# States by halves of the channels in a Mamba and feed-forward kernel: scans and products of 1024 over two states, B kept for the batch, new set-up and order

### Which function is being tuned?

```python
def step(h, inp):                       # for 16 states N, 256 inner channels
    dt_t, u_t, B_t, C_t = inp
    A_bar = jnp.exp(dt_t[..., None] * A)
    h = A_bar * h + dt_t[..., None] * B_t[:, None, :] * u_t[..., None]
    y = jnp.sum(h * C_t[:, None, :], axis=-1)
    return (h, y)
...
xz = _layernorm(x, norm_w, norm_b) @ W_in
x_ssm, z = jnp.split(xz, 2, axis=-1)
x_conv = _silu(conv4(x_ssm) + conv_b)
dt_low, B_mat, C_mat = jnp.split(x_conv @ W_x, [64, 80], axis=-1)
delta = jax.nn.softplus(dt_low @ W_dt + b_dt)
y = _selective_scan(x_conv, delta, -jnp.exp(A_log), B_mat, C_mat, D) * _silu(z)
mamba = x + y @ W_out
...
h = jax.nn.silu(_tlin(x, w1_w, w1_s)) * _tlin(x, w2_w, w2_s)
h = jax.nn.gelu(_tlin(h, h1_w, h1_s), approximate=False)
h = jax.nn.gelu(_tlin(h, h2_w, h2_s), approximate=False)
ffn = _tlin(h, w3_w, w3_s)
...
x = x + _layernorm(mamba(_layernorm(x)))
x = x + _layernorm(ffn(_layernorm(x)))
```

### Which lines change?

- A unit of work is now two states of one half of the channels (16 units a batch, the first half's 8 first). Two decays of 512 go side by side into a PSUM tile of two banks; there are two such tiles. One scan and one product of 1024 run over both. So that the scan starts again at the second state, `cut_decays` sets delta's first position to 1e18 once du is made, and the rates are kept at or below -1e-15, which makes the decay there 0.
- GpSimd's input is still 1024 wide, now one half by two states. `state` has 6 slots of 1024 in place of 8.
- y has one PSUM bank, used by one half after the other; the gate of the first half comes in the middle of the batch.
- B's eight groups have a slot each and are loaded once a batch; C is loaded twice a batch, for either half, in two slots (16 DMAs in place of 8).
- Set-up: loads are split over two queues in early ones, weights and late ones; the first step waits only for the early ones, and the weights are split in the second step.
- The order of all streams is new. ScalarE gets explicit table loads (`exp_table`) ahead of decays. Layers three and four of the feed-forward network of a batch move into the next step.

```diff
 SQUARE_SCALE, SQUARE_BIAS, SERIES_REST = 3.0 ** -0.5, -0.75 * 3.0 ** -0.5, 13.0 / 16.0
-H_SLOTS = 8
+H_SLOTS = 6
 B_GROUP = 2
-B_SLOTS = 2
-B_GROUPS = NS // B_GROUP
-CHUNKS = NS * DC
-RING = 3
+C_SLOTS = 2
+PAIRS = NS // B_GROUP
+UNITS = PAIRS * DC
+RING = 2
...
         du = sb("du", [P, 2, DC, SEQ])
-        state = sb("state", [P, H_SLOTS, DC, SEQ])
-        b_wide = sb("b_wide", [P, B_SLOTS, B_GROUP, SEQ])
-        c_wide = sb("c_wide", [P, B_SLOTS, B_GROUP, SEQ])
+        state = sb("state", [P, H_SLOTS, B_GROUP, SEQ])
+        b_wide = sb("b_wide", [P, PAIRS, B_GROUP, SEQ])
+        c_wide = sb("c_wide", [P, C_SLOTS, B_GROUP, SEQ])
...
-        y_ps = [ctx.enter_context(nc.psum_tensor(f"y{c}", [P, TT, P], F32)) for c in range(DC)]
-        ring = [ctx.enter_context(nc.psum_tensor(f"ring{k}", [P, SEQ], F32)) for k in range(RING)]
+        y_ps = ctx.enter_context(nc.psum_tensor("y", [P, TT, P], F32))
+        ring = [ctx.enter_context(nc.psum_tensor(f"ring{k}", [P, B_GROUP, SEQ], F32)) for k in range(RING)]
...
         dve_passed, pool_passed, sp_passed = sem("dve_passed"), sem("pool_passed"), sem("sp_passed")
-        loads = [(ident[:, :], ident_d), (nw[:, :], norm_w), (nb[:, :], norm_b),
...
         first = state[:, :, :, :].rearrange("p s c t -> p (s c t)")
         stage = {"h2": first[:, 0:HC * HID], "w1": first[:, HC * HID:(HC + 1) * HID], "w2": first[:, (HC + 1) * HID:(HC + 2) * HID]}
         stage = {n: t.rearrange("p (k d) -> p k d", k=split_shapes[n][1]) for n, t in stage.items()}
...
+        early = [(ident[:, :], ident_d), (nw[:, :], norm_w), (nb[:, :], norm_b),
+                 (du[:, 0, :, :].rearrange("p c t -> p (c t)"), conv_w_d.partition_broadcast(P)), (du[:, 1, 0, 0:DI], w_ssm_d),
+                 (w_z[:, :], w_z_d), (cb[:, :], conv_b), (w_x[:, :, :], w_x_d), (w_dt[:, :], w_dt_d), (bdt[:, :], b_dt),
+                 (skip[:, :], skip_d)]
+        weights = [(a_neg[:, :, :], a_log_d), (stage["h2"], h2_d), (stage["w1"], w1_d), (stage["w2"], w2_d)]
+        late = [(w_out[:, :, :], w_out_d), (h1[:, :, :], h1_d), (w3[:, :, :], w3_d), (s1[:, :], s1_d), (s2[:, :], s2_d),
+                (hs1[:, :], hs1_d), (hs2[:, :], hs2_d), (s3[:, :], s3_d)]
+        EARLY, WEIGHTS, LATE = 16 * len(early), 16 * len(weights), 16 * len(late)
+        SETUP = 3
...
-                    wait(sp, input_ready, b * NS + (g - B_SLOTS + 1) * B_GROUP)
+                    wait(sp, input_ready, (b - 1) * UNITS + PAIRS + g + 1)
                     stand(sp, sp_passed)
                     rows = bc_rows[s.slot(ahead), 0, g * B_GROUP:(g + 1) * B_GROUP, :]
-                    sp.dma_start(b_wide[:, g % B_SLOTS, :, :], rows.partition_broadcast(P)).then_inc(b_loaded[g % B_SLOTS], 16)
...
+            def c_groups(s, ahead, units):
+                if not s.has(ahead):
+                    return
+                b = s.i + ahead
+                for k in units:
+                    if k == 0:
                         sp.wait_ge(rows_stored, (b + 1) * 16)
                         stand(sp, sp_passed)
-                    wait(sp, prod_ready, b * CHUNKS + (g - B_SLOTS + 1) * B_GROUP * DC)
+                    wait(sp, prod_ready, b * UNITS + k - C_SLOTS + 1)
                     stand(sp, sp_passed)
+                    g = k % PAIRS
                     rows = bc_rows[s.slot(ahead), 1, g * B_GROUP:(g + 1) * B_GROUP, :]
-                    sp.dma_start(c_wide[:, g % B_SLOTS, :, :], rows.partition_broadcast(P)).then_inc(c_loaded[g % B_SLOTS], 16)
+                    sp.dma_start(c_wide[:, k % C_SLOTS, :, :], rows.partition_broadcast(P)).then_inc(c_loaded[k % C_SLOTS], 16)
...
             def step(s):
...
+                b_groups(s, 0, [7])
+                c_groups(s, -1, [15])
+                c_groups(s, 0, range(0, 3))
                 store_out(s, -3)
+                c_groups(s, 0, range(3, 6))
+                load_residual(s, 0)
+                load_x(s, 2)
+                c_groups(s, 0, [6])
+                store_rows(s, 1)
+                c_groups(s, 0, [7])
+                b_groups(s, 1, [0])
+                c_groups(s, 0, [8, 9])
+                b_groups(s, 1, [1])
+                c_groups(s, 0, [10])
+                b_groups(s, 1, [2])
+                c_groups(s, 0, [11])
+                b_groups(s, 1, [3, 4])
+                c_groups(s, 0, [12])
+                b_groups(s, 1, [5])
+                c_groups(s, 0, [13])
+                b_groups(s, 1, [6])
+                c_groups(s, 0, [14])
             sp.dma_start(x_in[:, :, :], x_of[0, 0]).then_inc(x_loaded, 16)
...
+            for to, source in early:
...
+                    k, j = divmod(q, B_GROUP)
+                    c, n = k // PAIRS, k % PAIRS * B_GROUP + j
                     act.wait_ge(delta_ready, b + 1)
-                    wait(act, prod_ready, ring_wait(b, q))
-                    nc.scalar.activation(ring[q % RING][:, :], delta[:, s.slot(ahead), c, :], ACT.Exp,
+                    wait(act, prod_ready, b * UNITS + k - RING + 1)
+                    nc.scalar.activation(ring[k % RING][:, j, :], delta[:, s.slot(ahead), c, :], ACT.Exp,
                                          scale=a_neg[:, c, n:n + 1]).then_inc(decay_ready, 1)
...
+            def weights_upper():
+                act.wait_ge(weights_loaded, WEIGHTS)
+                for n in stage:
+                    nc.scalar.activation(hi[n][:, :, :], stage[n], ACT.Copy).then_inc(w_hi, 1)
+                exp_table()
+                nc.scalar.activation(a_neg[:, :, :], a_neg[:, :, :], ACT.Exp).then_inc(a_exp, 1)
             def step(s):
...
+                if s.fixed and s.i == -AHEAD + 1:
+                    weights_upper()
+                if s.fixed and s.i == 0:
+                    act.wait_ge(a_ready, 1)
+                    act.wait_ge(late_loaded, LATE)
                 decays(s, -1, [30])
...
+                gated_rows(s, -1, [0])
                 normed_rows(s, 1)
                 decays(s, -1, [31])
+                skips(s, 0, [1])
+                decays(s, 0, [0, 1])
+                second_gelus(s, -2, [0, 1])
+                exp_table()
+                decays(s, 0, [2, 3])
+                gated_rows(s, -1, [1])
+                decays(s, 0, [4, 5])
+                second_gelus(s, -2, [2])
+                exp_table()
+                decays(s, 0, [6, 7])
+                second_gelus(s, -2, [3])
+                exp_table()
+                decays(s, 0, [8, 9])
+                o1_normed(s, -1)
+                decays(s, 0, [10])
                 result(s, -2)
...
+                decays(s, 0, [11])
+                x_conv_silus(s, 1, [0, 1])
                 z_silus(s, 1, [0])
...
+                exp_table()
+                decays(s, 0, [12, 13])
+                copy_x_dbl(s, 1)
+                upper_rows(s, -1)
+                decays(s, 0, [14])
+                softplus_abs(s, 1, [0])
+                decays(s, 0, [15])
+                softplus_relu(s, 1, [0])
+                gates(s, -1, [0, 1])
+                exp_table()
+                decays(s, 0, range(16, 20))
                 z_silus(s, 1, [1])
...
+                finish(s, -2)
+                gates(s, -1, [2, 3])
+                exp_table()
+                decays(s, 0, [20])
+                softplus_abs(s, 1, [1])
+                decays(s, 0, [21])
+                softplus_exp(s, 1)
+                softplus_square(s, 1)
+                decays(s, 0, [22])
                 skips(s, 1, [0])
...
+                decays(s, 0, [23])
+                softplus_log(s, 1)
+                softplus_relu(s, 1, [1])
+                decays(s, 0, [24, 25])
                 first_gelus(s, -1, [0])
                 first_gelus_upper(s, -1, [0])
...
                 first_gelus(s, -1, [1])
                 first_gelus_upper(s, -1, [1])
+                exp_table()
+                decays(s, 0, [26, 27])
                 first_gelus(s, -1, [2])
                 first_gelus_upper(s, -1, [2])
...
                 first_gelus(s, -1, [3])
                 first_gelus_upper(s, -1, [3])
...
+                exp_table()
+                decays(s, 0, [28, 29])
+            for to, source in weights:
+                act.dma_start(to, source).then_inc(weights_loaded, 16)
+            for to, source in late:
+                act.dma_start(to, source).then_inc(late_loaded, 16)
+            act.wait_ge(early_loaded, EARLY)
             act.wait_ge(setup_done, SETUP)
             all_steps(act, step)
...
                 b = s.i + ahead
-                for n in units:
-                    g, k = n // B_GROUP, n % B_GROUP
+                for k in units:
+                    c, g = divmod(k, PAIRS)
                     pool.wait_ge(du_ready, b + 1)
-                    pool.wait_ge(b_loaded[g % B_SLOTS], (b * (B_GROUPS // B_SLOTS) + g // B_SLOTS + 1) * 16)
-                    wait(pool, y_added, b * NS + n - H_SLOTS + 1)
```

(195 more changed lines are left out.)

221 lines of the change are left out of this document (42 added, 179 removed).

### Where does the old version spend its time?

One profiled execution on the slowest core, in us unless ns is written; L12 is line 12 of the kernel. 1 busy time (PEld: TensorE's weight loads), 2 busy tenths in 40 slices (PEclk: granted clock), 3 DMA queues, 4 the chain that ended last, 5 costly groups with the idle time before them and its releaser, 6 DMA issues. The chain is left out here.

```text
span 1389.9 us, 18855 instructions
## 1 busy us (share of the span) xinstructions
PE 1087.3 (78%) x4673; PEld 696.8 (50%) x4673; DVE 1177.9 (85%) x1754; ACT 1107.7 (80%) x1481; POOL 932.7 (67%) x855
## 2 busy tenths in 40 slices
PE   0646887888888888988788898888879888886856
PEld 0334555554646555454645555454545546464533
DVE  1299898998999999899999998998998999899820
ACT  1555898988798898889889897988888898987732
POOL 3376767868686767858676784867677586857422
PEclk9875999999999999999999999999999999998978
DMA  3243332424243342433333242334324242433200
GB/s 124 70 152 124 121 109 91 162 77 146 91 137 110 126 133 66 156 103 110 132 121 115 89 148 91 121 116 136 101 103 140 84 140 97 129 120 125 68 0 17
DMA packets 66323, 152.95 MB, mean 110 GB/s; under 512 B 6896, under 2 KB 32176, under 8 KB 65968
## 3 DMA queue, kind: packets, MB, share of 16 engines
q1 hardware_dynamic: 66224, 151.93, 33.3%
HBM read 146.67 MB, written 5.24 MB: 109 GB/s over the span
## 5 line engine op out<-in xcount | busy, mean ns | idle before, releaser
L607 POOL TENSOR_TENSOR state<-du,b_wide 128x1024 f32<-128x1024 f32 x256 | 598.6, 2369 | 203.6 <-DVE du L865 176.8
L767 DVE TENSOR_TENSOR_SCAN ring<-ring,state 128x512 f32<-128x512 f32 x512 | 615.4, 1220 | 66.9 <-ACT ring L332 61.4
L332 ACT ACTIVATE ring<-delta,a_neg 128x512 f32<-128x512 f32 x512 | 340.4, 683 | 61.4 <-DVE state L780 58.3
L780 DVE TENSOR_TENSOR state<-ring,c_wide 128x512 f32<-128x512 f32 x512 | 343.2, 682 | 5.1
L989 PE MATMUL y<-ident,state 128*128 128x128 f32 x2048 | 269.9, 287 | 33.3 <-DVE state L780 33.3
L989 PEld LDWEIGHTS y<-ident,state 128*128 128x128 f32 x2048 | 248.2, 149 | 77.3 <-DVE state L780 53.7
L1004 PE MATMUL work<-hid_a,h 128*128 128x512 f32 x512 | 247.2, 640 | 15.9 <-DVE hid_a L876 15.9
L332 ACT ACT_TABLE_LOAD x136 | 174.5, 1283 | 9.4 <-DVE state L780 7.0
L1004 PEld LDWEIGHTS work<-hid_a,h 128*128 128x128 f32 x512 | 103.7, 205 | 151.3 <-issue 128.6
L715 POOL TENSOR_TENSOR hid_b_lo<-whole,hid_b_hi 128x512 fp32r<-128x512 f32 x64 | 81.2, 1269 | 76.6 <-ACT whole L510 45.4
L1027 PE MATMUL work<-hid_b_hi,h_hi 128*128 128x512 f32 x256 | 78.0, 427 | 57.3 <-ACT hid_a L532 29.8
(11 more groups left out here) (105 smaller groups left out, 1471.2 us busy)
## 6 DMA issues: line engine op xcount, KB each, us to landing
b_wide<-bc_rows SPq DMA_DIRECT2D x128, 512.0 KB, 4.3
c_wide<-bc_rows SPq DMA_DIRECT2D x128, 512.0 KB, 4.0
x_in<-in_x SPq DMA_DIRECT2D x16, 256.0 KB, 4.6
x_res<-in_x SPq DMA_DIRECT2D x16, 256.0 KB, 4.5
out<-out_t SPq DMA_DIRECT2D x16, 256.0 KB, 4.4
h<-in_h SPq DMA_DIRECT2D x1, 1024.0 KB, 5.2
state<-in_h SPq DMA_DIRECT2D x1, 1024.0 KB, 5.7
bc_rows<-dbl SPq DMA_DIRECT2D x16, 64.0 KB, 4.5
```

Source lines behind the costliest of these rows:

```text
L332: nc.scalar.activation(ring[q % RING][:, :], delta[:, s.slot(ahead), c, :], ACT.Exp, scale=a_neg[:, c, n:n + 1]).then_inc(decay_ready, 1)
L607: nc.gpsimd.tensor_tensor(state[:, n % H_SLOTS, :, :], du[:, s.slot(ahead), :, :], b_wide[:, g % B_SLOTS, k:k + 1, :].to_broadcast([P, DC, ...
L767: nc.vector.tensor_tensor_scan(ring[q % RING][:, :], ring[q % RING][:, :], state[:, n % H_SLOTS, c, :], 0.0, ALU.mult, ALU.add).then_inc(s ...
L780: nc.vector.tensor_tensor(state[:, n % H_SLOTS, c, :], ring[q % RING][:, :], c_wide[:, g % B_SLOTS, k, :], ALU.mult).then_inc(prod_ready, 1)
```

### What were the times without the change?

| what | value |
|---|---|
| time, median of 3 runs | 1392.12 us (1391.89 to 1397.72) |
| the profiled execution's own time | 1392.0 us |
| its span | 1389.9 us |
| mean granted TensorE clock | 0.924 |
| VectorE busy | 1177.9 us (85%) |
| ScalarE busy | 1107.7 us (80%) |
| TensorE matmuls busy | 1087.3 us (78%) |
| GpSimd busy | 932.7 us (67%) |
| scans, 128x512, 512 of them | 615.4 us, 1220 ns each |
| products, 128x512, 512 of them | 343.2 us, 682 ns each |
| decays, 128x512, 512 of them | 340.4 us, 683 ns each |
| ScalarE table loads, 277 in the larger groups | 1283 ns each |
| moved by DMA | 152.95 MB, 110 GB/s |

### What was predicted before the run?

VectorE was taken to bound the kernel in the steady stretch. From 1392 us, 62 us off the steady part, 18 us off the start and 3 us more at the end gave 1315 us, range 1285 to 1348.

### Faster or slower?

The kernel now needs 5.6% less time.

The kernel after takes 1316.18 us (median of 4 runs, 1312.57 to 1317.89) against 1392.22 us before; the ratio is 0.9437, with a 95% interval of 0.9407 to 0.9467. The profiled execution took 1317.89 us, its span is 1316.1 us, the mean granted clock of TensorE 0.916.

What follows compares the result with a forecast made beforehand.

Steps and rivals of the forecast that it cites:

- VectorE's work: Steady part, VectorE: joining scans and products in pairs saves 32 x 0.155, about 5.0 us a batch.
- Waits for decays: Steady part: VectorE and ScalarE, nearly equally busy and joined by two wide slots, give back about 1 us a batch.
- The table loads: ScalarE, steady part: loads go from some 17 to 16 a batch, partly ahead of the wait; no time given.
- The start: Before the first du, at 63.9 us: first batch not behind all loads, weights split, 18 us off.
- The end: End of the kernel: two layers moved one step later add 3 us.
- The way to the other side: Units wait 0.5 us more for C or y, ScalarE adds 0.1, start gives nothing: about 1467 us; chance of slower 0.06.

### Why the prediction came out right in its sum and wrong in its terms

I forecast 1315 us, and 1316.2 was measured. That the two are so close is luck, because errors cancel: I put 5.0 us a batch to less work on VectorE and gave 1.0 us back in waits; 1.3 us of work went and 3.4 us of idle time. The main cause of the gain is that VectorE hardly waits for decays any more, 1.8 us in 500 where it was 26.9.

**VectorE's work: mis-sized.** I took 155 ns off for each pair of narrow instructions joined, by their durations (2 x 682 ns against the 1203 ns of an operation of 1024), and so 5.0 us less work a batch. Instructions without a wait between them overlap: two scans of 512 take 2.33 us from the start of the first to the end of the second and one of 1024 takes 2.29; two products take 1.27 and one 1.23. The saving is 0.04 us each so, and 0.05 and 0.06 us from start to start. With 512-wide scans and products put back the new kernel took 1318.9 and 1328.8 us in the two runs that can be compared, 3 and 13 us more, where my term would have asked for some 76. The Trainium skill, Vector Engine (DVE) Microarchitecture Reference, section 5.2, puts the fixed cost at about 75 ns an instruction "after queue overlap"; these timelines show a little less, 40 to 60 ns. VectorE's busy time in fact fell by 1.3 us a batch, from 72.3 to 71.0.

**Contention: missed.** Part of that small saving was lost again. The 1024-wide add on delta went from 1203 to 2246 ns and the predicated copy from 1279 to 2001 ns, though neither was changed. Before, GpSimd stood still while they ran, because it waited for their result:

```profile
684.65 6.99 POOL L607 TENSOR_TENSOR state<-du,b_wide 128x1024 f32<-128x1024 f32 x3 [10.54 <-DVE du L865]
```

Now du is made about two units before the end of the batch and GpSimd has inputs of the current batch to make at that time. Its own operation, usually 2.37 us, takes up to 3.46 us there (start us, us; GpSimd, then VectorE):

```profile
703.97 3.45 POOL L641 TENSOR_TENSOR state<-du,b_wide 128x1024 f32<-128x1024 f32 x1
```

```profile
706.26 2.24 DVE L898 TENSOR_TENSOR delta<-delta,du 128x1024 f32<-128x1024 f32 x1
```

The wide product, which has one input in PSUM, stays at 1218 ns with GpSimd just as busy. The Trainium skill, SBUF — State Buffer, section "Who interferes with whom", says that a VectorE instruction with two SBUF inputs contends with a GpSimd instruction that reads SBUF, and one with at most one does not; these rows agree. The effect was there before too: the operation on sp_abs, with two inputs in SBUF, took 2971 ns beside GpSimd's inputs and takes 2208 ns now. In sum the five operations that make delta and du cost about 1.3 us a batch more than before. No run took the contention away alone.

**Waits for decays: the wrong sign.** I expected 1 us a batch more of waits, since VectorE and ScalarE would both be nearly full and joined by two slots only. VectorE's idle time fell by 3.4 us a batch instead, from 6.1 to 2.7, and this is the larger part of the 4.7 us that a batch gained. In 500 us of the steady part VectorE waited 26.9 us for decays before and 1.8 us after. I had counted slots, two for three, and not chunks: two slots of two banks hold four chunks of 512 where the three banks before held three. With the stock cut to three chunks (and narrow instructions) the new kernel took 1504.8 us, some 170 to 180 us more than with four. So the new order needs the fourth; but that is also 7% above the old kernel, which had three, so the number says nothing of the bank's share in the gain.

**The table loads: not in the sum.** I had counted one load fewer a batch and mentioned that they come ahead of the wait, without a price. Their number hardly changed (277 before, 278 after), but eight a batch are now explicit and ahead of the wait. Taking these eight out of the new kernel cost 33 us (1349.0 us), and VectorE's waits came back: 15.1 us of 500 for decays, and 12 and 7 us more for C and for TensorE's projection. The same loads put into the old order gained nothing (ratio 1.0059): there ScalarE was already idle at some decays and late at others.

**The order.** With narrow instructions and without explicit loads the new kernel is at 1362.6 us and still 2.7% faster than before, 30 to 38 us; 7.8 us of that is the set-up. VectorE then waits 8.2 us of 500 for decays, against 26.9 in the old kernel, and 15.8 us for C. So the new order with its fourth bank, y and C by halves, took most of the waits for decays away without the loads. Which of these did it stays open. The one piece of it that I tried in the old kernel, a GELU moved out from in front of three decays, made it 1.5% slower, because the waits came back at the next stretch. A TensorE with less to do did not shorten the old kernel (ratio 0.9979), but it left ScalarE's waits for TensorE nearly as they were, so it settles nothing about them. Of the 76 us, then, about 31 to 33 hang on the place of the loads, 3 to 13 on the width, and 30 to 38 on the rest, the set-up included.

**The start: too large.** I expected 18 us. The first du came at 51.2 us in place of 63.9, 12.7 us earlier, but then the weights' reductions and the rates, which had moved behind it, held the first scan until 59.9 us in place of 67.7. So 7.8 us were gained.

**The end: too small.** I expected 3 us more and it was 7.9. Two layers of the batch before the last now fall into it, and every step keeps its explicit table loads although there are no decays left. From the last product on ScalarE is busy 46.45 us, against 20.70 before, and loads tables 21 times, where it did so twice. Some of the loads stand on the last chain:

```profile
1293.32 1.19 ACT L330
1294.60 1.28 ACT L542
...
1296.61 1.28 ACT L330
1297.89 1.28 ACT L542
1299.19 0.70 ACT hid_a L542
```

How the 7.9 us divide between the two was not tried.

**The way to the other side**, in which each unit waits 0.5 us more for C or y and ScalarE holds VectorE up, did not come: the doubled loads of C cost VectorE 6.1 us in 720, under 0.7 us a batch, and waits for y did not grow.

### What carries over to other kernels?

The saving of a wider instruction is read from start to start, or from the span of two that follow each other without a wait, and not from the difference of durations: here it was 0.04 to 0.06 us and not 0.15. Between two engines that are both nearly full, count the stock in units of work and compare it with the longest stretch in which the producer does something else; a table load belongs ahead of the wait, but whether it gains depends on the order around it: here the same kind of loads was worth 33 us in one order and nothing in the other. An operation moved to a time when GpSimd is at work can double in length if both its inputs lie in SBUF (1203 to 2246 ns here). The end grew by 7.9 us here with explicit loads in it that no decay needs, so such extra work of a step is worth leaving out of the steps that drain the pipeline; no run tried this.

### What did the runs show of the hardware that I had not expected?

- TensorE with less work was granted a lower clock: without the lower parts' products the mean fell from 0.924 to 0.89 in the old kernel and from 0.916 to 0.87 in the new one, and the new one became 14 us slower. Not all matmuls took longer, and that the clock is the reason was not shown.
- A switch of ScalarE's table takes 1.28 us and the next instruction follows at once: in the new kernel a load starts at 702.63 us and the decays behind it at 703.93 us. The Trainium skill, ScalarE: Activation LUTs, section "What ACT_TABLE_LOAD costs", gives the same 1283 ns and a drain of about 1380 ns on top; no such drain shows in this trace, and the trace decides.
